# One transfer per half block for the parts of four tables, and VectorE's sums over whole blocks

## The chip, the cores and the metric

The kernel runs on one core of one Trainium2 chip. The metric is the device time of one execution in microseconds (us), from runs on the chip.

## The reference, cut to what matters

The model is two "macaron" layers on 4096 tokens of 256 values (2 sequences of 2048). The tokens stay in on-chip memory as `x`, 32 tiles of 128 tokens. In order:

```
x = x + 0.5 * moe32(layernorm(x))          # 32 experts, top 4, capacity 160  ("ffn0a")
x = x + gated_linear_attention(layernorm(x))                                # "attn0": project, attend
x = x + 0.5 * moe32(layernorm(x))                                           # "ffn0b"
x = x + 0.5 * moe8(layernorm(x))           # 8 experts, top 2               # "ffn1a"
x = x + recurrent_mixing(layernorm(x))                                      # "attn1"
x = x + 0.5 * moe8(layernorm(x))                                            # "ffn1b"
```

What the change touches is the end of each 32-expert layer: the outputs of the experts are scattered to the tokens, and each token's new value is the sum of its residual, the shared experts' output and up to four routed rows.

## The kernel before, in words

**The four tables.** A 32-expert layer collects its result in off-chip memory, in `sums`, which holds NTAB = 4 tables with one row of 256 float32 for each token. Table 0 starts with the residual, table 1 with the shared experts' output, two with zeros; the routed rows are then added by indirect transfers with addition (L737). The layer's result for a token is the sum of its four rows. A stage that follows, `project` after ffn0a and `ffn1` after ffn0b, needs that sum in `x`, so its engines load the parts and add them block by block. A block is BT = 4 tiles (512 tokens), and there are NB = 8 blocks. The parts of one block of all four tables are 4 x 512 x 1 KB = 2 MB.

**The class `Combine`** holds this work. Its buffer `parts` has room for exactly one block: two halves (2 tiles each) of four tables. Nothing is buffered twice: the parts of block b+1 may only be loaded once those of block b have been added.

- `sp_first(n)` (L1317) loads table n's part of block 0 at the end of the 32-expert layer, as soon as the last indirect additions to that table have landed; two transfers of 256 KB, one for each half. `dve_first(n)` (L1330) adds the tables one after another.
- `sp(b)` (L1323) is SyncE's part for block b: for each half it waits until VectorE has added that half of block b-1, then starts four transfers of 256 KB, one for each table. `sp(1)` still runs in the 32-expert layer, right behind `sp_first(3)`.
- `dve(j, half)` (L1347) is VectorE's part: one addition of 128x1024 elements, in which tables 0 and 1 take up tables 2 and 3 (L1352), one of 128x512 that writes `x` (L1361), and a 1-element memset behind a wait. Blocks 2 and 3 (LATE) have one 128x512 addition more (L1357 and L1359), since `x` holds the shared experts' output there.

**The stage `project`** runs `rounds_two_ahead` on VectorE. In round b it first adds the second half of block b+1 and takes that block's layernorm moments (L227, L232), then clips z (L1500), normalises block b+1 (L243, which TensorE's transposes at L276 wait for), makes the running sum (L1508), adds the first half of block b+2, and then multiplies the projections (L1518 to L1521).

**The stage `ffn1`** (name `ffn1a` where it follows the tables) runs `staged` rounds. A round works on up to five blocks at once: j2 (two ahead: parts and moments), j1 (transposes and router scores), j0 (gates), je (the experts' hidden values) and jy (the output). Its order on VectorE is written out by hand, in four steps m = 0 to 3. Step m holds `hidden(je, m, 0)` (the product silu x b, L2085), some of the gates' small operations, and `hidden(je, m, 1)` (L2090, product with the spread gate from `ps_c`). Between them lie: in m = 0 the first half's sum, in m = 1 `add(jy, 0)` (L2096), in m = 2 the second half's sum and the moments, in m = 3 `add(jy, 1)` and the last gate operation, which writes `split` (L2075).

TensorE's order in a round, also by hand: transposes of `split` (L2239), turned scores (L2230), `up(je, 1)` (L2249), `spread(je, 0)` (L2258, writes `ps_c`), `down(jy, 0)` (L2268), `up(je, 2)`, `spread(je, 1)`, transposes of j1 (L276), `up(je, 3)`, `spread(je, 2)`, `down(jy, 1)`, `score(j1)` (L2224), `spread(je, 3)`, `up(j0, 0)`. There is one `ps_c`, so `spread(je, m)` waits for the L2090 of the step before, and L2090 of step m waits for `spread(je, m)`. In rounds 0 and 1 of ffn1a the blocks 2 and 3 are added, in the next four, which run in a loop, the blocks 4 to 7.

## Time and profile before

| | |
|---|---|
| median of 3 runs (lowest, highest) | 1146.94 us (1146.87, 1148.68) |
| profiled execution, its own time | 1146.33 us |
| its span, first to last instruction | 1143.0 us |
| outside the span | 3.3 us |
| busy: TensorE, VectorE, ScalarE, GpSimd | 1020.0, 724.4, 556.5, 378.3 us |
| mean granted TensorE clock, share of full speed | 0.937 |
| transfers of table parts | 128 of 256 KB, median 3.6 us from issue to landing |
| stage `project` | about 249 to 366 us of the span |
| stage `ffn1a` | about 745 to 872 us of the span |

Times in the rows below are us from the start of the span. In a timeline row the first two numbers are the start and the duration, and brackets at its end hold the idle time of the engine before it and what ended that. PE is TensorE, DVE VectorE, ACT ScalarE, POOL GpSimd, SPq SyncE's queue of transfers. L12 is line 12 of the kernel.

### The profile page before, as it was taken

The page shows a single profiled execution, that of the slowest core. Times are in us where ns is not written, and L with a number is a line of the kernel's source. Part 1 is how long each engine was busy: PE and PEld are TensorE (multiplying, and loading weights), DVE is VectorE, ACT ScalarE, POOL GpSimd, SP SyncE. Part 2 cuts the span into 40 slices and gives each one's busy share as a digit, 9 for nine tenths or more (in the row PEclk, how much of TensorE's full clock was granted, in tenths as well). Part 3 has the DMA queues.
Part 4 walks back from the last instruction along what each step waited for, and adds up shares of the span by engine and source line. Part 5 has one row for each costly group of instructions (what it writes and reads, how often), then busy time and mean ns, then how long its engine had stood idle before and what let it go on. Part 6 is the DMA issues. An engine that isn't in the chain of part 4 may idle for free. (4 is left out here: it accounts for less than half of the span.)

```text
span 1143.0 us, 17155 instructions
## 1 busy us (share of the span) xinstructions
PE 1020.0 (89%) x5108; PEld 607.1 (53%) x5108; DVE 724.4 (63%) x2533; ACT 556.5 (49%) x1066; POOL 378.3 (33%) x448
## 2 busy tenths in 40 slices
PE   6999799969998899989998899867896999976997
PEld 4756566546664566656666566523333555642343
DVE  4588333157884476664797222378874899954885
ACT  6722233326665754549422333256664555425884
POOL 3006767800000233213017887311101355511110
PEclk9999899979999799989999999968888899997999
DMA  9849988854531702004429888664400000000012
GB/s 325 330 153 318 175 213 186 158 177 136 165 111 48 293 38 92 29 14 172 166 71 162 200 194 178 179 198 145 147 0 1 1 0 0 1 1 0 19 56 74
DMA packets 81126, 140.71 MB, mean 123 GB/s; under 512 B 17776, under 2 KB 48864, under 8 KB 78944
## 3 DMA queue, kind: packets, MB, share of 16 engines
q1 hardware_dynamic: 65696, 117.58, 29.7%
q0 software_dynamic: 15360, 22.29, 13.0%
q8 instruction: 32, 0.52, 0.2%
q14 instruction: 38, 0.31, 0.1%
HBM read 82.17 MB, written 58.72 MB: 123 GB/s over the span
## 5 line engine op out<-in xcount | busy, mean ns | idle before, releaser
L737 POOL DMA_INDIRECT ffn_sums<-ffn0a_xT,ffn0a_into x40 | 62.6, 1566 | 20.0 <-issue 8.7
L737 POOL DMA_INDIRECT ffn_sums<-ffn0b_xT,ffn0b_into x40 | 62.5, 1563 | 14.0 <-issue 8.9
L1769 POOL TENSOR_TENSOR attn_attend_state_m<-attn_attend_state,attn_attend_heads 128x512 f32<-128x512 f32 x15 | 19.1, 1272 | 87.4 <-DVE attn_attend_state L1811 81.8
L2627 PE MATMUL attn_ps_k<-attn_xk,mixing_wk 128*128 128x512 f32 (+1 forms) x96 | 46.7, 610 | 0.0
L1193 DVE TENSOR_TENSOR ffn0b_h<-ffn0b_sg,ffn0b_ps_b 128x160 f32<-128x160 f32 x32 | 10.3, 321 | 56.7 <-ACT ffn0b_sg L1028 56.6
L2632 PE MATMUL attn_ps_r<-attn_xr,mixing_wr 128*128 128x512 f32 (+1 forms) x96 | 45.2, 593 | 0.9 <-DVE attn_out L2496 0.9
L866 PE MATMUL ffn0b_ps_b<-ffn0b_early,main_x 128*128 128x160 f32 x256 | 42.2, 309 | 3.5 <-DMA main_x<-w_experts 3.1
L1193 DVE TENSOR_TENSOR ffn0a_h<-ffn0a_sg,ffn0a_ps_b 128x160 f32<-128x160 f32 x32 | 10.3, 321 | 54.9 <-ACT ffn0a_sg L1028 54.8
L888 PE MATMUL ffn0b_ps_b<-main_x,ffn0b_h 128*32 128x256 f32 (+2 forms) x144 | 44.2, 408 | 0.0
L2642 PE MATMUL attn_ps_y<-mixing_wv,attn_out 128*128 128x256 f32 (+1 forms) x192 | 43.0, 380 | 1.2 <-DVE attn_out L2496 1.2
L888 PE MATMUL ffn0a_ps_b<-main_x,ffn0a_h 128*32 128x256 f32 (+2 forms) x144 | 43.5, 403 | 0.0
L866 PE MATMUL ffn0a_ps_b<-ffn0a_early,main_x 128*128 128x160 f32 x256 | 42.3, 310 | 0.9 <-DMA main_x<-w_experts 0.9
L1790 DVE COPY_PREDICATED main_spare<-attn_attend_causal,attn_attend_ps_a 128x1024 f32<-128x1024 int32 x32 | 40.0, 1304 | 4.6 <-issue 3.0
L866 PEld LDWEIGHTS ffn0b_ps_b<-ffn0b_early,main_x 128*128 128x128 f32 x256 | 37.4, 193 | 9.0 <-DMA main_x<-w_experts 4.0
L2642 PEld LDWEIGHTS attn_ps_y<-mixing_wv,attn_out 128*128 128x128 f32 (+1 forms) x192 | 36.4, 190 | 10.1 <-issue 3.3
L866 PEld LDWEIGHTS ffn0a_ps_b<-ffn0a_early,main_x 128*128 128x128 f32 x256 | 37.6, 194 | 6.5 <-issue 3.8
L2486 DVE TENSOR_TENSOR_SCAN attn_st<-mixing_keep,attn_carry,attn_kr 128x512 f32<-128x512 f32 (+1 forms) x24 | 32.2, 1342 | 9.7 <-ACT attn_kr L2587 9.7
L1352 DVE TENSOR_TENSOR main_spare<-main_spare 128x1024 f32<-128x1024 f32 x28 | 34.1, 1216 | 5.4 <-PEq L618 5.4
L256 POOL TENSOR_TENSOR attn_head_ln_ve<-attn_head_ln_moments,attn_head_ln_eps 128x4 f32<-128x4 f32 x8 | 2.1, 266 | 104.1 <-DVE attn_head_ln_moments L232 104.1
L309 POOL TENSOR_TENSOR main_ln_ve<-main_ln_moments,main_ln_eps 128x4 f32<-128x4 f32 x8 | 2.0, 253 | 100.1 <-DVE main_ln_moments L232 100.1
L1811 DVE SCALAR_TENSOR_TENSOR attn_attend_state<-attn_attend_state,attn_decay,attn_attend_ps_s 128x256 f32<-128x256 f32 x32 | 13.9, 477 | 33.2 <-PE attn_attend_ps_s L1909 33.2
L1924 PE MATMUL attn_attend_ps_w<-attn_attend_wo,attn_attend_cent 128*128 128x256 f32 x128 | 31.5, 391 | 2.1 <-DVE attn_attend_cent L1805 2.1
(511 smaller groups left out, 2747.9 us busy)
## 6 DMA issues: line engine op xcount, KB each, us to landing
main_spare<-ffn_sums SPq DMA_DIRECT2D x128, 256.0 KB, 3.6
main_x<-w_experts SPq DMA_DIRECT2D x16, 1536.0 KB, 7.7
ffn_sums<-main_lent SPq DMA_DIRECT2D x36, 512.0 KB, 5.8
ffn_sums<-main_x SPq DMA_DIRECT2D x28, 512.0 KB, 4.1
ffn_rows<-ffn0a_early SPq DMA_DIRECT2D x8, 512.0 KB, 9.7
ffn_rows<-ffn0b_early SPq DMA_DIRECT2D x8, 512.0 KB, 2.8
x_out<-main_x SPq DMA_DIRECT2D x8, 512.0 KB, 2.9
main_x<-x_in SPq DMA_DIRECT2D x3, 1024.0 KB, 10.5
```

The lines of the kernel that those rows point to most:

```text
L737: g.indirect_dma_start(out=sums[:, :], out_offset=IndirectOffsetOnAxis(ap=into[:, at, j:j + 1], axis=0), in_=ys[:, n % NY, :], in_offset=N ...
L866: ins = mm(ps_b[:, p, j * CAP:(j + 1) * CAP], we[:, r, n, j, k * F:(k + 1) * F], xgT[:, k, e // ME % 2, e % ME].rearrange("p a b -> p (a b)"),
L888: ins = mm(ps_b[row:row + m, 2 + piece % 2, 0:D], eh[:, p, at:at + m], we[:, r, n, 2, :], start=True, stop=True)
L1193: v.tensor_tensor(eh[:, p, :], esg[:, p, :], ps_b[:, p, CAP:2 * CAP], ALU.mult).then_inc(eh_made, 1)
L1352: v.tensor_tensor(parts[:, half, 0:2], parts[:, half, 0:2], parts[:, half, 2:4], ALU.add)\
L1769: g.tensor_tensor(state_m[:], state[:], heads[:].unsqueeze(1).to_broadcast([P, 2, D]), ALU.mult).then_inc(s_masked, 1)
L1790: vec.copy_predicated(att[:, p, s].rearrange("p (r n) i -> p r n i", n=2), causal[:].unsqueeze(1).unsqueeze(1).to_broadcast([P, 4, 2, P]), ...
L1924: ins = mm(ps_w[:, s, :], cent[:, 1 - p, k, s, :], wo[:, k, :], start=k == 0, stop=k == KD - 1)
L2486: v.tensor_tensor_scan(st[0:rows, m % 2], keep[0:rows, m:m + 1].to_broadcast([rows, BN]), kr[0:rows, m % 2], carry[0:rows, p, m:m + 1], AL ...
L2627: ins = mm(ps_k[0:rows, m % 2], wk[:, k, at:at + rows], xk[:, p, k, :], start=k == 0, stop=k == KD - 1)
L2632: ins = mm(ps_r[0:rows, m % 2], wr[:, k, at:at + rows], xr[:, p, k, :], start=k == 0, stop=k == KD - 1)
L2642: ins = mm(ps_y[:, t, :], out[0:rows, p, m, t * P:(t + 1) * P], wv[0:rows, m, :], start=m == 0, stop=m == NMH - 1)
```

## The change

The four tables' parts of a half block are loaded by one transfer of 1 MB with a four-dimensional access pattern (`by_row`) in place of four of 256 KB. Both halves of block b are issued after one wait, for the whole block b-1 to be added. In `sp_first` the two transfers of a table become one of 512 KB. VectorE waits for both halves and adds whole blocks: 128x2048 elements, then 128x1024 (for blocks 2 and 3 twice), one memset. In `project` the whole sum of block b+2 stands where its first half stood. In `ffn1` it stands at the end of step m = 1, where the halves stood in m = 0 and m = 2.

```diff
+        self.by_row = sums.rearrange("(n r) d -> n r d", n=NTAB)[:, 0:T].rearrange("n (q t) d -> q n t d", q=P)
...
     def sp_first(self, n):
 
+        rows = tables(self.sums)[n][:, 0:BT].rearrange("q (h t) d -> q h t d", h=2)
+        self.nc.sync.dma_start(self.parts[:, :, n], rows).then_inc(self.first_landed[n], 16)
+
+    def sp(self, b):
+        self.nc.sync.wait_ge(self.added, 4 * b)
         for half in range(2):
-            tiles = slice(half * (BT // 2), (half + 1) * (BT // 2))
-            self.nc.sync.dma_start(self.parts[:, half, n], tables(self.sums)[n][:, tiles]).then_inc(self.first_landed[n], 16)
-
-    def sp(self, b):
-        for half in range(2):
-            self.nc.sync.wait_ge(self.added, 4 * (b - 1) + 2 * half + 2)
             tiles = slice(b * BT + half * (BT // 2), b * BT + (half + 1) * (BT // 2))
-            for n in range(NTAB):
-                self.nc.sync.dma_start(self.parts[:, half, n], tables(self.sums)[n][:, tiles]).then_inc(self.landed[half], 16)
+            self.nc.sync.dma_start(self.parts[:, half], self.by_row[:, :, tiles]).then_inc(self.landed, 16)
...
-    def dve(self, j, half):
...
+    def dve(self, j):
+
+        (b, p, i), v, parts = j, self.nc.vector, self.parts
+        rows = self.x[:, ds(b * BT, BT), :].rearrange("p (h t) d -> p h t d", h=2)
+        v.wait_ge(self.landed, 32 * b)
+        v.tensor_tensor(parts[:, :, 0:2], parts[:, :, 0:2], parts[:, :, 2:4], ALU.add).then_inc(self.added, 2)
+        v.wait_ge(self.added, 4 * b + 2)
         if isinstance(b, int) and b in LATE:
...
+            v.tensor_tensor(rows, parts[:, :, 0], rows, ALU.add).then_inc(self.late_step, 1)
+            v.wait_ge(self.late_step, LATE.index(b) + 1)
+            v.tensor_tensor(rows, parts[:, :, 1], rows, ALU.add).then_inc(self.added, 2)
         else:
-            v.tensor_tensor(rows, parts[:, half, 0], parts[:, half, 1], ALU.add).then_inc(self.added, 1)
-        v.wait_ge(self.added, 4 * b + 2 * half + 2)
+            v.tensor_tensor(rows, parts[:, :, 0], parts[:, :, 1], ALU.add).then_inc(self.added, 2)
+        v.wait_ge(self.added, 4 * b + 4)
         v.memset(self.waiter[:], 0.0)
...
-                    combine.dve((1, 1, 0), 0)
+                    combine.dve((1, 1, 0))
...
                     if following:
-                        combine.dve(following, 1)
...
                     if second:
-                        combine.dve(second, 0)
+                        combine.dve(second)
...
-                        if m == 0 and j2 and combine:
-                            combine.dve(j2, 0)
+                        if m == 1 and j2 and combine:
+                            combine.dve(j2)
                         if m == 2 and j2:
-                            if combine:
-                                combine.dve(j2, 1)
                             moments(j2)
```

## Rows read from the trace of the kernel before

**Rows 1.** TensorE's waits in four looped rounds: total us, times, longest us.

```profile
PE ffn1a_ps_g L2239 <- DVE ffn1a_split L2075: 6.1, 2, 3.4
```

**Rows 2.** Engines in two looped rounds: us busy, then PEclk (granted clock), DMA share, GB/s.

```profile
777.50:793.40 15.90, 13.38 (x56) 5.75 (x56) 13.09 (x51) 9.59 (x19) 2.19 (x6) 0.79 0.45 147
793.40:808.20 14.80, 12.11 (x56) 5.26 (x56) 13.12 (x50) 9.56 (x19) 1.70 (x4) 0.88 0.44 145
```

**Rows 3.** Timeline of VectorE in ffn1a, from the first to the third looped round.

```profile
781.15 0.69 DVE L2090 TENSOR_TENSOR ffn1a_h<-ffn1a_prod,ffn1a_ps_c 128x512 bf16<-128x512 bf16 x1 [1.07 <-PE ffn1a_ps_c L2258]
781.75 1.22 DVE L1352 TENSOR_TENSOR main_spare<-main_spare 128x1024 f32<-128x1024 f32 x1
...
784.01 0.43 DVE L2085 TENSOR_TENSOR ffn1a_prod<-ffn1a_silu,ffn1a_b 128x512 bf16<-128x512 bf16 x1
...
784.85 0.68 DVE L2090 TENSOR_TENSOR ffn1a_h<-ffn1a_prod,ffn1a_ps_c 128x512 bf16<-128x512 bf16 x1
...
786.99 0.69 DVE L2090 TENSOR_TENSOR ffn1a_h<-ffn1a_prod,ffn1a_ps_c 128x512 bf16<-128x512 bf16 x1 [0.45 <-PE ffn1a_ps_c L2258]
787.59 1.22 DVE L1352 TENSOR_TENSOR main_spare<-main_spare 128x1024 f32<-128x1024 f32 x1
...
789.69 0.42 DVE L227 BATCH_NORM_STATS2 main_ln_stats<-main_x 128x6 f32 x1
...
796.40 0.69 DVE L2090 TENSOR_TENSOR ffn1a_h<-ffn1a_prod,ffn1a_ps_c 128x512 bf16<-128x512 bf16 x1 [0.53 <-PE ffn1a_ps_c L2258]
...
800.10 0.68 DVE L2090 TENSOR_TENSOR ffn1a_h<-ffn1a_prod,ffn1a_ps_c 128x512 bf16<-128x512 bf16 x1
...
801.82 0.69 DVE L2090 TENSOR_TENSOR ffn1a_h<-ffn1a_prod,ffn1a_ps_c 128x512 bf16<-128x512 bf16 x1
...
811.77 0.69 DVE L2090 TENSOR_TENSOR ffn1a_h<-ffn1a_prod,ffn1a_ps_c 128x512 bf16<-128x512 bf16 x1 [1.07 <-PE ffn1a_ps_c L2258]
```

**Rows 4.** Timeline of TensorE, the second spread of the same two rounds.

```profile
784.36 0.39 PE L2258 MATMUL ffn1a_ps_c<-ffn1a_gate_t,main_pick 16*128 16x512 bf16 x1
...
798.82 0.39 PE L2258 MATMUL ffn1a_ps_c<-ffn1a_gate_t,main_pick 16*128 16x512 bf16 x1
```

**Rows 5.** Timeline of VectorE, second L2090 of the first round without a sum.

```profile
846.09 0.69 DVE L2090 TENSOR_TENSOR ffn1a_h<-ffn1a_prod,ffn1a_ps_c 128x512 bf16<-128x512 bf16 x1 [2.24 <-PE ffn1a_ps_c L2258]
```

**Rows 6.** Source view of L1361: ns min/median/max, first and last start, forms.

```profile
L1361 DVE TENSOR_TENSOR main_x<-main_spare x20: 691/692/694, 252.6 to 834.4; 128x512 f32<-128x512 f32 x12, 128x512 f32 x8
```

**Rows 7.** Source view of L1328, all eight transfers of block 1: after ffn0b, after ffn0a.

```profile
L1328 SPq DMA_DIRECT2D main_spare<-ffn_sums x8: 320/432/434, 734.4 to 737.6; - x8
...
DMA to landing us min/median/max: 2.6/4.4/5.9
...
L1328 SPq DMA_DIRECT2D main_spare<-ffn_sums x8: 320/432/435, 238.9 to 242.1; - x8
...
DMA to landing us min/median/max: 2.7/4.3/5.2
```

**Rows 8.** Timeline of VectorE in the first rounds of ffn1a.

```profile
745.13 1.22 DVE L1352 TENSOR_TENSOR main_spare<-main_spare 128x1024 f32<-128x1024 f32 x1 [5.35 <-PEq L618]
...
754.33 1.20 DVE L1352 TENSOR_TENSOR main_spare<-main_spare 128x1024 f32<-128x1024 f32 x1
...
762.88 0.19 DVE L2075 TENSOR_TENSOR ffn1a_split<-ffn1a_gate,ffn1a_split 128x32 bf16<-128x32 f32 x1
...
771.18 0.69 DVE L2090 TENSOR_TENSOR ffn1a_h<-ffn1a_prod,ffn1a_ps_c 128x512 bf16<-128x512 bf16 x1
```

**Rows 9.** Timeline of TensorE, transposes of `split` in round 0.

```profile
763.74 0.39 PE L2239 MATMUL ffn1a_ps_g<-main_ident,ffn1a_split 128*16 128x128 bf16 x4
```

**Rows 10.** Timeline of TensorE in `project`, waits between 270 and 350 us.

```profile
278.39 1.09 PE L276 MATMUL attn_project_ps_t<-main_con,attn_project_ln_xn 128*128 128x128 f32 x8 [0.39 <-DVE attn_project_ln_xn L243]
...
292.41 1.09 PE L276 MATMUL attn_project_ps_t<-main_con,attn_project_ln_xn 128*128 128x128 f32 x8 [0.45 <-DVE attn_project_ln_xn L243]
```

**Rows 11.** Timeline of VectorE at the end of ffn0a, the last table's addition.

```profile
238.16 1.29 DVE L1343 TENSOR_TENSOR main_x<-main_spare 128x512 f32<-128x512 f32 x2 [0.83 <-DMA main_spare<-ffn_sums]
```

More of the change, by code:

```diff
@@ L1309, in __init__ @@
             .rearrange("p (h n t d) -> p h n t d", h=2, n=NTAB, d=D)
+        self.by_row = sums.rearrange("(n r) d -> n r d", n=NTAB)[:, 0:T].rearrange("n (q t) d -> q n t d", q=P)
         self.waiter = sc.sb(f"{name}_waiter", [P, 1])
-        self.landed = [sc.sem(f"{name}_landed{half}") for half in range(2)]
+        self.landed = sc.sem(f"{name}_landed")
         self.added = sc.sem(f"{name}_added")
@@ L1333, in dve_first @@
         if n == 1:
-            v.wait_ge(self.first_landed[0], 32)
+            v.wait_ge(self.first_landed[0], 16)
         else:
             v.wait_ge(self.first_step, n - 1)
-        v.wait_ge(self.first_landed[n], 32)
+        v.wait_ge(self.first_landed[n], 16)
         if n < NTAB - 1:
@@ L1345, in dve_first @@
         v.memset(self.waiter[:], 0.0)
-    def dve(self, j, half):
-        (b, p, i), v, n, parts = j, self.nc.vector, BT // 2, self.parts
-        rows = self.x[:, ds(b * BT + half * n, n), :]
-        v.wait_ge(self.landed[half], 16 * NTAB * b)
-        v.tensor_tensor(parts[:, half, 0:2], parts[:, half, 0:2], parts[:, half, 2:4], ALU.add)\
-            .then_inc(self.added, 1)
-        v.wait_ge(self.added, 4 * b + 2 * half + 1)
+    def dve(self, j):
[4 more added lines that the diff above has]
+        v.wait_ge(self.added, 4 * b + 2)
         if isinstance(b, int) and b in LATE:
-            count = 2 * LATE.index(b) + half + 1
-            v.tensor_tensor(rows, parts[:, half, 0], rows, ALU.add).then_inc(self.late_step, 1)
-            v.wait_ge(self.late_step, count)
-            v.tensor_tensor(rows, parts[:, half, 1], rows, ALU.add).then_inc(self.added, 1)
-        else:
-            v.tensor_tensor(rows, parts[:, half, 0], parts[:, half, 1], ALU.add).then_inc(self.added, 1)
-        v.wait_ge(self.added, 4 * b + 2 * half + 2)
+            v.tensor_tensor(rows, parts[:, :, 0], rows, ALU.add).then_inc(self.late_step, 1)
+            v.wait_ge(self.late_step, LATE.index(b) + 1)
+            v.tensor_tensor(rows, parts[:, :, 1], rows, ALU.add).then_inc(self.added, 2)
+        else:
+            v.tensor_tensor(rows, parts[:, :, 0], parts[:, :, 1], ALU.add).then_inc(self.added, 2)
+        v.wait_ge(self.added, 4 * b + 4)
         v.memset(self.waiter[:], 0.0)
@@ L2125, in _ @@
                 if combine:
-                    combine.dve(number(1), 0)
-                    combine.dve(number(1), 1)
+                    combine.dve(number(1))
                 moments(number(1))
```

## The prediction

> **What bounds the kernel now.** The page came first: TensorE is busy 89% of the span, VectorE 63%, but the share is a mean over stages, so the two stages that the change touches were read one by one. The waits and the timeline of `project` show TensorE without a pause but for two short ones, both for VectorE's normalised block [rows 10]. In ffn1a it is the other way round. TensorE waits for `split`, the last thing VectorE makes in a round [rows 1], and VectorE hardly waits: in the round from 781.15 to 796.40 its waits in these rows are 0.45 and 0.53, in the next 1.07 [rows 3]. So a looped round, 15.25 and 15.37 long from one first L2090 to the next [rows 3], is VectorE's list of work plus what TensorE makes it wait. The question here is not how much work VectorE loses, but whether its order still covers those waits. The granted clock is 0.79 and 0.88 of full in these two rounds [rows 2]: TensorE falls to the lower of its two levels, 1.2 GHz, after each pause before `split`.
>
> **VectorE's work.** An addition of 128x1024 takes 1.22, one of 128x512 takes 0.692 [rows 6, 8], so 512 elements more cost 0.53, and 128x2048 comes to 1.22 + 2 x 0.53 = 2.28. In a looped round a half sum takes 2.26 with its gaps (781.75 to 784.01), the other 2.10 (787.59 to 789.69) [rows 3]; of 2.26 the two additions are 1.91, so gaps are 0.35. A whole sum is 2.28 + 1.22 + 0.35 = 3.85. That is 4.36 - 3.85 = 0.5 saved a block. By itself it would give 6 x 0.5 = 3 us in ffn1a.
>
> The Trainium skill ("VectorE: DVE Perf Modes", The TRN2 errata) puts the fixed term of such an operation at about 150 cycles. Two fewer of them and one memset in a block then save about 0.3 to 0.4 us, so by the page too the work shrinks; the sum here goes by the rows.
>
> **What the new order uncovers, in the four looped rounds.** Between the first and the second L2090 lie 3.70 in both rounds (781.15 to 784.85, 796.40 to 800.10) [rows 3], of which 2.26 are the half sum. The second L2090 also needs TensorE's second spread, which ends at 784.75 and 799.21 [rows 4], that is 3.60 and 2.81 after the first. Take the half sum out and VectorE needs only 1.44, but still can't go on before 3.65 or 2.85: most of what was removed here turns into waiting. The round without a sum shows that wait: 2.24 [rows 5]. The whole sum goes between the second and the third L2090, where the rows have 1.72 (800.10 to 801.82) without a wait: 1.72 + 3.85 = 5.6, and nothing waits there, as TensorE runs ahead. From the third L2090 to the next first, 9.41 and 9.95 lose the other half sum, 2.10. So:
> - first round: 3.65 + 5.6 + 7.31 = 16.56, against 15.25: +1.3;
> - second: 2.85 + 5.6 + 7.85 = 16.30, against 15.37: +0.9.
>
> Two pairs: +4.5, if the clock keeps its pattern. It may do better: the third spread's L2090 now comes late, so TensorE stops once before its fourth spread and once, shorter, before `split`, instead of up to 3.4 at one place [rows 1]. If every round had the better clock in both places, 2.85 + 5.6 + 7.31 = 15.76 against a mean of 15.31, four rounds: +1.8. I take the middle, +3.1. The lower bound is no waiting at all for the second spread: 1.44 + 5.6 + (7.31 or 7.85), which is -0.9 and -0.5, four rounds -2.8. The upper is +4.5.
>
> **The transfer, in rounds 0 and 1 of ffn1a.** `parts` holds one block, so a load starts only when the sum before it has ended. Before, each half went by itself and half of a load lay beside the other half's sum; now all of it lies behind. A block of 2 MB in eight transfers took 737.6 - 734.4 + 5.9 = 9.1, and 242.1 - 238.9 + 5.2 = 8.4 [rows 7]. The issues take 0.43 each, but the eighth landed 5.9 after its issue and the first 2.6: the data were behind, not the issues, so two issues in place of eight give little. I take 8.5 for the new pair.
> - The sum of block 1 starts at 745.13 [rows 8] and now takes some 3.6, to 748.7; block 2 lands at 757.2. VectorE wants it at about 754.9: at 754.33, where the first half's sum began [rows 8], plus the small operations of step m = 1 that now precede it, about 0.6 by what lies between product and second L2090 (784.01 to 784.85) [rows 3]. It waits 2.3. The sum of a late block is 2.28 + 1.22 + 1.22 and gaps of 0.1, 4.8 in place of 5.4. `split` was ready at 763.07 [rows 8] and comes at 764.8. TensorE wanted it at 763.74 [rows 9]: 0.7 of the loss falls into its slack and 1.1 stays.
> - Block 3's load starts at 762.0, lands at 770.5, and its sum ends at 775.3. The third L2090 comes at 775.8 instead of 771.18 [rows 8], but with no half sum (2.7 for a late block) behind it: 1.9 late in all.
>
> Each 0.1 of transfer time moves this by about 0.2: +1.7 at 8.4, +3.1 at 9.1, and nothing at 7.4 or less. From block 4 on, a round leaves 16 - 3.9 = 12 for a load: covered. Value +1.9, ends 0 and +3.1. The mixing weights' loads that SyncE issues behind block 3 come in its wake, and nothing needs them before ffn1a ends.
>
> **Where it gains.** In `project`, the half sum at the head of a round goes, so moments and normalised block come some 2 us earlier, and the two pauses of 0.39 and 0.45 [rows 10] vanish: -0.8 (ends 0 and -0.8). The sum before L1518 is longer by up to 2 us; L1518 to L1521 then come later, but TensorE asks for their result only in the next round, behind its projections. A round there is 292.41 - 278.39 = 14.0 [rows 10], or 13.2 without the pause and its start; 13.2 less 3.6 leaves 9.6 for a load, and 8.4 behind a late block: just enough. At the end of ffn0a, the last table's two transfers held VectorE 0.83 [rows 11]; one of 512 KB spares an issue of 0.43: -0.5 (ends 0 and -0.8). After ffn0b that addition did not wait for its transfer, so no gain there. `sp(1)` starts 0.6 later there, since it needs both halves added: at 735.0, plus 8.5 or 9.1, lands by 744.1, still before 745.13 [rows 8].
>
> **Sum.** -0.5 - 0.8 + 1.9 + 3.1 = +3.7 us. Every stage behind ffn1a starts when it ends, so the loss reaches the end. The profiled execution took 1146.33 (span 1143.0, 3.3 around it): 1150.0. It lies 0.6 under the median, so the median becomes 1146.94 + 3.7 = 1150.6.
>
> The Trainium skill speaks both ways on "DMA: Bandwidth & Descriptors". "Rules for kernel authors" wants a load issued early and its semaphore waited on late, which speaks against this change, and the rows of block 2 agree. "Bandwidth" wants transfers of at least 1 MiB, which speaks for it: with its 2.0 us plus bytes at 436 GB/s, two queued transfers of 1 MB would land in an estimated 6.8, not 8.5.
>
> **Rivals.**
> 1. The large transfers are faster. If the pair lands in under 7.4, the stall of rounds 0 and 1 is gone: -0.5 - 0.8 + 0 + 3.1 = +1.8, 1148.7, no change that can be told. For: each issue's own start and finish fall away. Against: the eight overlapped already [rows 7]. This is what the page's rule on size would do. 14%.
> 2. The clock evens out: the better level in every looped round (+1.8) and little stall (+0.3): +0.8, 1147.7, same. For: shorter pauses. Against: the clock fell in each of the rounds shown [rows 2], and the pauses are shorter, not gone. 18%.
> 3. The other side: TensorE keeps 2.4 GHz throughout, reaches its second spread in time and VectorE's saving arrives whole. Looped rounds -2.8, stall +0.3, the gains -1.3: -3.8, 1143.1, faster. It decides where the stretch from first to second L2090 falls under 15.31 - 5.6 - 7.58 = 2.1. The better row has 2.81 [rows 4]. 8%.
> 4. The four-dimensional transfer is slower, 10.5 a block: two more us cost four more in rounds 0 and 1, and `project` loses its gain: +8.5, 1155.4. 10%.
>
> My forecast: 50%, by itself 1148.5 to 1153.5. A measurement of this kernel can't tell less than about 0.2%, 2.3 us, from no change. Slower: forecast but for 0.03 of it, and rival 4, 0.57. Same: rivals 1 and 2 and that 0.03, 0.35. Faster: 0.08. The range, 1145.5 to 1154.8, leaves out rival 3 and half of rival 4.
>
> **What would show it.** In looped rounds: L2090 waits 1 to 2 us for `ps_c` at the second spread, 2.8 to 3.7 between first and second, 5.6 between second and third, rounds of 15.8 to 16.6. L1352 of 2048 elements at 2.28. In rounds 0 and 1: VectorE waits for the transfer, some 2 us and then 1. `project` without the two pauses. The prediction is wrong if that transfer stall is missing, if TensorE's second spread comes within 2.1, or if the looped rounds are under 15.3.

## The result, and the profile after

| | before | after |
|---|---|---|
| median (lowest to highest) of 6 runs | 1146.9 us (1143.84 to 1149.11) | 1152.09 us (1151.6 to 1154.58) |
| profiled execution, its own time | 1146.33 us | 1152.2 us |
| its span | 1143.0 us | 1149.0 us |
| mean granted TensorE clock | 0.937 | 0.935 |

The ratio is 1.0059 with a 95% interval of 1.0038 to 1.0080: slower, by 0.6%. The forecast was 1150.6 us, with a range of 1145.5 to 1154.8.

To see where the 6.0 us of span come from, the two traces are cut at the same instructions. The "lead-in" is the time from ffn1a's first sum to the first L2090 of the first looped round, the "loop" runs from there to the first L2090 of the first round without a sum. In the changed kernel the lines have other numbers: L2090 is L2086, `split` is written at L2071, the spread is L2251, the transposes of `split` L2232.

| piece of the span | before | after | difference |
|---|---|---|---|
| start to project's first operation of TensorE | 249.29 | 249.05 | -0.2 |
| to project's last projection (L1622, L1618) | 115.64 | 114.54 | -1.1 |
| to ffn0b's first operation of TensorE (attend) | 146.29 | 143.88 | -2.4 |
| to ffn1a's first sum (ffn0b) | 233.91 | 236.69 | +2.8 |
| ffn1a's lead-in | 36.02 | 38.18 | +2.2 |
| the loop | 61.19 | 67.26 | +6.1 |
| to the first L2090 of ffn1a's last round | 19.99 | 19.85 | -0.1 |
| to the end of the span | 280.67 | 279.55 | -1.1 |

The loop is where the time went. VectorE's timeline there, of the changed kernel, answers to [rows 3]:

```profile
782.34 0.69 DVE L2086 TENSOR_TENSOR ffn1a_h<-ffn1a_prod,ffn1a_ps_c 128x512 bf16<-128x512 bf16 x1 [0.64 <-PE ffn1a_ps_c L2251]
...
785.44 0.69 DVE L2086 TENSOR_TENSOR ffn1a_h<-ffn1a_prod,ffn1a_ps_c 128x512 bf16<-128x512 bf16 x1 [1.41 <-PE ffn1a_ps_c L2251]
...
786.65 2.28 DVE L1351 TENSOR_TENSOR main_spare<-main_spare 128x2048 f32<-128x2048 f32 x1
789.08 1.23 DVE L1358 TENSOR_TENSOR main_x<-main_spare 128x1024 f32 x1
...
791.03 0.69 DVE L2086 TENSOR_TENSOR ffn1a_h<-ffn1a_prod,ffn1a_ps_c 128x512 bf16<-128x512 bf16 x1
...
798.91 0.69 DVE L2086 TENSOR_TENSOR ffn1a_h<-ffn1a_prod,ffn1a_ps_c 128x512 bf16<-128x512 bf16 x1 [0.97 <-PE ffn1a_ps_c L2251]
...
802.26 0.69 DVE L2086 TENSOR_TENSOR ffn1a_h<-ffn1a_prod,ffn1a_ps_c 128x512 bf16<-128x512 bf16 x1 [1.84 <-PE ffn1a_ps_c L2251]
```

The half sum behind the first L2086 is gone, and at the second VectorE stands for 1.41 and 1.84 until TensorE's spread is there. The sum of a whole block is 2.28 and 1.23. From the second to the third L2086 it takes 5.59, and in the other three rounds 5.59 to 5.60. From the third to the next first it takes 7.88.

TensorE's timeline over the same stretch (pauses and second spreads) answers to [rows 4]:

```profile
785.02 0.38 PE L2251 MATMUL ffn1a_ps_c<-ffn1a_gate_t,main_pick 16*128 16x512 bf16 x1
...
791.87 0.37 PE L2251 MATMUL ffn1a_ps_c<-ffn1a_gate_t,main_pick 16*128 16x512 bf16 x1 [1.46 <-DVE ffn1a_h L2086]
795.41 0.58 PE L2232 MATMUL ffn1a_ps_g<-main_ident,ffn1a_split 128*16 128x128 bf16 x4 [2.20 <-issue]
...
801.84 0.39 PE L2251 MATMUL ffn1a_ps_c<-ffn1a_gate_t,main_pick 16*128 16x512 bf16 x1
```

It has two pauses in a round now, 1.46 before the fourth spread, which waits for the late third L2086, and 2.20 before the transposes of `split`. The kernel before had one in each looped round, of 2.42 to 2.68. Engines in the four looped rounds of the changed kernel, the columns as in [rows 2]:

```profile
782.34:798.91 16.57, 12.90 (x57) 5.67 (x57) 12.91 (x47) 9.94 (x21) 1.66 (x4) 0.81 0.40 137
798.91:815.70 16.79, 13.15 (x57) 5.69 (x57) 12.77 (x46) 9.44 (x20) 1.70 (x4) 0.80 0.37 126
815.70:832.65 16.95, 13.29 (x57) 5.77 (x57) 12.82 (x47) 9.51 (x20) 1.65 (x4) 0.80 0.37 124
832.65:849.60 16.95, 13.34 (x57) 5.77 (x57) 12.77 (x46) 9.44 (x20) 1.70 (x4) 0.80 0.00 0
```

The two windows of [rows 2] begin elsewhere in a round. Cut at the first L2090 like these, the first two rounds of the kernel before are:

```profile
781.15:796.40 15.25, 12.82 (x57) 5.47 (x57) 13.13 (x49) 9.42 (x20) 1.65 (x4) 0.84 0.42 139
796.40:811.77 15.37, 12.66 (x57) 5.54 (x57) 13.00 (x50) 9.73 (x20) 1.70 (x4) 0.83 0.42 138
```

The other two have 0.84 and 0.83 again. So the granted clock of a round falls from 0.83 or 0.84 to 0.80 or 0.81, and the rounds are longer: TensorE spends more time at 1.2 GHz in each.

VectorE in the lead-in of the changed kernel, against [rows 8]:

```profile
744.16 2.29 DVE L1351 TENSOR_TENSOR main_spare<-main_spare 128x2048 f32<-128x2048 f32 x1 [5.42 <-PEq L618]
...
756.04 2.29 DVE L1351 TENSOR_TENSOR main_spare<-main_spare 128x2048 f32<-128x2048 f32 x1 [2.48 <-DMA main_spare<-ffn_sums]
...
770.38 2.28 DVE L1351 TENSOR_TENSOR main_spare<-main_spare 128x2048 f32<-128x2048 f32 x1
...
775.89 0.69 DVE L2086 TENSOR_TENSOR ffn1a_h<-ffn1a_prod,ffn1a_ps_c 128x512 bf16<-128x512 bf16 x1
```

Its wait for block 2 is 2.48; for block 3 it doesn't wait. The source view of the load of block 2 in the changed kernel, against [rows 7]:

```profile
L1327 SPq DMA_DIRECT2D main_spare<-ffn_sums x2: 366/434/501, 747.8 to 748.2; - x2
...
DMA to landing us min/median/max: 5.4/6.6/7.7
```

From the first issue to the second landing: 748.2 - 747.8 + 7.7 = 8.1 for 2 MB. Over all 14 blocks loaded by such a pair it takes 8.1 to 9.5, in the mean 8.5. The timelines of TensorE in project and of VectorE at ffn0a's end, against [rows 10, 11]:

```profile
277.78 1.04 PE L276 MATMUL attn_project_ps_t<-main_con,attn_project_ln_xn 128*128 128x128 f32 x8
...
291.12 1.04 PE L276 MATMUL attn_project_ps_t<-main_con,attn_project_ln_xn 128*128 128x128 f32 x8
...
237.92 1.29 DVE L1342 TENSOR_TENSOR main_x<-main_spare 128x512 f32<-128x512 f32 x2 [0.93 <-DMA main_spare<-ffn_sums]
```

Project's two pauses are gone. The last table's addition still waits for its transfer, 0.93 in place of 0.83.

### The profile page after: what moved, and what is told of

It is laid out like the page before. It is cut to its first block and busy times, and to the rows that moved or that the text cites. A ratio compares the mean times of both kernels' runs of the same rounds, so it can differ in the third digit from the quotient of the medians.

```text
span 1149.0 us, 17032 instructions
## 1 busy us (share of the span) xinstructions
PE 1022.7 (89%) x5108; PEld 607.8 (53%) x5108; DVE 719.4 (63%) x2487; ACT 555.9 (48%) x1066; POOL 378.0 (33%) x448
## 5 line engine op out<-in xcount | busy, mean ns | idle before, releaser
L737 POOL DMA_INDIRECT ffn_sums<-ffn0b_xT,ffn0b_into x40 | 62.5, 1563 | 16.2 <-issue 9.5
L1351 DVE TENSOR_TENSOR main_spare<-main_spare 128x2048 f32<-128x2048 f32 x14 | 32.0, 2288 | 8.0 <-PEq L618 5.4
L2086 DVE TENSOR_TENSOR ffn1a_h<-ffn1a_prod,ffn1a_ps_c 128x512 bf16<-128x512 bf16 x32 | 21.9, 684 | 19.5 <-PE ffn1a_ps_c L2251 19.3
```

The costliest lines, as they stand in the source:

```text
L737: g.indirect_dma_start(out=sums[:, :], out_offset=IndirectOffsetOnAxis(ap=into[:, at, j:j + 1], axis=0), in_=ys[:, n % NY, :], in_offset=N ...
L1351: v.tensor_tensor(parts[:, :, 0:2], parts[:, :, 0:2], parts[:, :, 2:4], ALU.add).then_inc(self.added, 2)
L2086: v.tensor_tensor(h[:, p, m], prod[:, q], ps_c[:], ALU.mult).then_inc(h_made, 1)
```

## The experiments

All ratios are to the kernel before, from runs on the same chip, with their 95% intervals. The lead-in, the loop and the loop's granted clock are from each kernel's trace:

| kernel | ratio | lead-in | loop | clock in loop |
|---|---|---|---|---|
| before | 1 | 36.02 | 61.19 | 0.83 |
| changed | 1.0059 [1.0038, 1.0080] | 38.18 | 67.26 | 0.80 |
| loop_sum_first | 0.9956 [0.9937, 0.9975] | 38.15 | 56.08 | 0.94 |
| halves_at_m1 | 1.0069 [1.0039, 1.0099] | 37.15 | 68.74 | 0.80 |
| old_transfers | 1.0070 [1.0045, 1.0094] | 39.33 | 67.10 | 0.81 |
| large_transfers_alone | 1.0003 [0.9982, 1.0023] | 35.18 | 60.95 | 0.84 |
| filler_matmuls | 0.9975 [0.9956, 0.9994] | 39.28 | 57.13 | 1.00 |
| fillers_before_split | 0.9982 [0.9959, 1.0006] | 38.72 | 57.71 | 0.99 |
| fillers_before_spread | 1.0096 [1.0066, 1.0125] | 38.38 | 69.22 | 0.80 |
| before_with_fillers | 0.9951 [0.9922, 0.9980] | 36.95 | 57.30 | 0.97 |
| project_alone | 0.9971 [0.9950, 0.9991] | 35.71 | 61.24 | 0.83 |
| halves_then_whole | 0.9914 [0.9887, 0.9940] | 35.31 | 53.63 | 0.98 |

### Which part costs: the place, the size, the transfers

**loop_sum_first.** The changed kernel, with the whole sums of the looped rounds at the end of m = 0.

```diff
-                        if m == 1 and j2 and combine:
+                        if j2 and combine and m == (1 if isinstance(j2[0], int) and j2[0] in LATE else 0):
                             combine.dve(j2)
```

> The changed kernel, but in ffn1a the whole sum of blocks 4 to 7 (the four looped rounds) stands at the end of step m = 0, where it covers the wait for TensorE's second spread; blocks 2 and 3 stay at m = 1. Transfers and whole sums stay as changed. My theory (the place of the sum costs the time): first to second L2086 1.44 + 3.85 = 5.3 us, second to third 1.7 to 2.2, third to the next first 7.3 to 7.9, so rounds of 14.3 to 15.3 us instead of 16.6 to 17.0; the time falls by 6 to 9 us against the changed kernel, to 1143 to 1146 us, slightly faster than before. Rival (the whole-block wait and the late loads cost it): the loop stays at 67 us and the time at 1152 us. A second rival (the lower clock costs it, whatever the order): h2 to h1 stretches stay long, rounds of 16 us or more.

The ratio is 0.9956 and the loop 56.08. VectorE's timeline of this kernel:

```profile
811.60 0.69 DVE L2086 TENSOR_TENSOR ffn1a_h<-ffn1a_prod,ffn1a_ps_c 128x512 bf16<-128x512 bf16 x1
812.20 2.28 DVE L1351 TENSOR_TENSOR main_spare<-main_spare 128x2048 f32<-128x2048 f32 x1
814.63 1.23 DVE L1358 TENSOR_TENSOR main_x<-main_spare 128x1024 f32 x1
...
816.90 0.68 DVE L2086 TENSOR_TENSOR ffn1a_h<-ffn1a_prod,ffn1a_ps_c 128x512 bf16<-128x512 bf16 x1
818.62 0.69 DVE L2086 TENSOR_TENSOR ffn1a_h<-ffn1a_prod,ffn1a_ps_c 128x512 bf16<-128x512 bf16 x1
```

The sum lies where TensorE makes its second spread, no L2086 in these rows waits, and 5.30 + 1.72 takes the place of some 3.4 + 5.6. The lead-in, whose order is that of the changed kernel, stays at 38.15. So the loop's loss is in the place of the sum and not in its size.

The gain is larger than was expected, about 1% against the changed kernel, with rounds of 13.46 to 14.49. The order of the first two stretches gives 2.0 in the round shown. The other 1.4 come from the third stretch, which is 6.4 in three of the rounds, where 7.3 to 7.9 was expected; the granted clock is 1.00 in the second and third round and 0.87 and 0.88 in the others. This run thus changes the place and the clock together. In the first looped round the sum of block 4 also waits 0.98 for its load.

**halves_at_m1.** The kernel before, its transfers and half sums untouched, but both half sums at the end of m = 1.

```diff
-                        if m == 0 and j2 and combine:
+                        if m == 1 and j2 and combine:
                             combine.dve(j2, 0)
+                            combine.dve(j2, 1)
                         if m == 2 and j2:
-                            if combine:
-                                combine.dve(j2, 1)
```

> The kernel before with one edit: in ffn1a both half sums stand one after the other at the end of step m = 1; eight transfers, half sums and per-half waits as before. Theory (place): the looped rounds lengthen as in the changed kernel, by 1.3 to 1.8 us each, plus 0.5 for the work that half sums cost more: rounds of 17 to 17.4 us, loop 68 to 70 us against 61.2, and little loss in rounds 0 and 1 since the first half still loads early; 1153 to 1156 us in all. Rival (single load behind the whole sum): rounds stay at 15.3 us and the time at 1147 us.

The ratio is 1.0069, the loop 68.74. That is the loss of the changed kernel, from the place alone, with none of the other edits. From the second to the third L2090 it takes 6.10 in place of the changed kernel's 5.6: the whole sum is worth 0.5 a round, as was reckoned. Here VectorE doesn't wait for a transfer in ffn1a, and still the lead-in is 37.15, 1.1 more than before. That much of a longer lead-in can come from the place alone.

**old_transfers.** The changed kernel with eight transfers of 256 KB after its one wait.

```diff
-            self.nc.sync.dma_start(self.parts[:, half], self.by_row[:, :, tiles]).then_inc(self.landed, 16)
+            for n in range(NTAB):
+                self.nc.sync.dma_start(self.parts[:, half, n], tables(self.sums)[n][:, tiles]).then_inc(self.landed, 16)
...
-        v.wait_ge(self.landed, 32 * b)
+        v.wait_ge(self.landed, 32 * NTAB * b)
```

> The changed kernel with eight transfers of 256 KB for a block in place of two of 1 MB, all behind the one wait for the whole block before. Theory: the data set the landing, not the issues, so the block lands 8.4 to 9.1 us after its first issue against 8.1, the sum of block 2 waits 2.7 to 3.5 us instead of 2.5, and the time is that of the changed kernel plus 0 to 2 us (1152 to 1154). Rival (the four-dimensional transfer is slow): block 2 lands earlier and the time falls by 2 us or more.

The ratio is 1.0070, and its interval holds the changed kernel's 1.0059. VectorE's timeline and the source view of the eight loads of block 2, of this kernel:

```profile
754.32 2.29 DVE L1352 TENSOR_TENSOR main_spare<-main_spare 128x2048 f32<-128x2048 f32 x1 [3.26 <-DMA main_spare<-ffn_sums]
```

```profile
L1328 SPq DMA_DIRECT2D main_spare<-ffn_sums x8: 327/432/436, 745.0 to 748.3; - x8
...
DMA to landing us min/median/max: 2.9/4.4/6.0
```

By these rounded figures the load takes 748.3 - 745.0 + 6.0 = 9.3, by the trace's own 9.2: 1.05 more than by two transfers, and just above the expected 9.1. The wait grows by 0.8 and the lead-in by 1.15. Block 2 is an unfavourable case: over all 14 blocks the eight take 8.3 to 9.7, in the mean 8.7 against 8.5.

**large_transfers_alone.** The kernel before with one transfer of 1 MB for each half, and everything else left.

```diff
...
-            for n in range(NTAB):
-                self.nc.sync.dma_start(self.parts[:, half, n], tables(self.sums)[n][:, tiles]).then_inc(self.landed[half], 16)
+            self.nc.sync.dma_start(self.parts[:, half], self.by_row[:, :, tiles]).then_inc(self.landed[half], 16)
...
-        v.wait_ge(self.landed[half], 16 * NTAB * b)
+        v.wait_ge(self.landed[half], 16 * b)
```

> The kernel before with one edit: each half block is loaded by one transfer of 1 MB; half sums, their places and the wait for each half as before. Theory: the loads were covered before, so nothing changes: within 0.2% of 1146.9 us, looped rounds 15.3 us, no wait of VectorE for a table part in ffn1a. Rival (large transfers help by themselves): faster by 1 us or more. Rival (they collide with other loads or come in bursts that slow other engines): slower by 2 us or more.

The ratio is 1.0003. VectorE waits for no load in ffn1a, before or here, so what the transfers gain isn't seen. The lead-in of 35.18 is 0.8 shorter than before, at a granted clock of 0.74 in place of 0.69; why the clock differs there was not tested. The size of the transfers is no part of the loss.

### Why the loop costs twice the forecast: the clock

The remaining question was whether the lower clock makes the rounds long, or only comes with them. Extra matmuls whose result nobody needs can tell: they fill TensorE's pauses and give VectorE no other work.

**filler_matmuls.** The changed kernel with ten extra matmuls before the transposes of `split` and eight before the fourth spread, in rounds with a block two ahead and one in the experts' step. They write an unused half of the gates' psum bank; their result isn't used.

```diff
...
+                def fill(n):
+                    for _ in range(n):
+                        mm(ps_f[:], ident16[:], w2[:, 0, :], start=True, stop=True)
...
+                    if j2 and je and combine:
+                        fill(10)
                     if je:
                         gates(je)
...
+                    if j2 and je and combine:
+                        fill(8)
                     if je:
                         spread(je, 3)
```

> The changed kernel with extra work: in each ffn1a round that has a block two ahead and one in the experts' step, TensorE gets ten more matmuls (128x128 weights, 256 columns) before its transposes of split and eight more before the fourth spread, into an unused half of the gates' psum bank; their result isn't used. They fill the two places in which TensorE paused in the looped rounds. Theory (the four looped rounds cost 6.1 us and not 3.1 because TensorE, with two pauses, is at the lower clock for a longer part of each round): the granted clock of the loop rises, the stretch from first to second h product falls from 3.1-3.5 to some 2.5-3.0, a looped round from 16.8 to 15.6-16.2, and the time falls by 2 to 5 us against the changed kernel, to a ratio to before of 1.001 to 1.004. Rival (the order alone costs it, the clock does nothing to the chain between the engines): rounds stay at 16.6 to 16.9 or grow by what the extra matmuls hold back, ratio 1.006 or above.

With more work the kernel becomes faster than the changed one by some 0.8% (0.9975 against 1.0059), and faster than the kernel before. A round of it, engines as above:

```profile
793.37:807.67 14.30, 12.62 (x74) 6.29 (x74) 12.91 (x47) 9.30 (x20) 1.70 (x4) 1.00 0.45 148
```

VectorE's h products in that round:

```profile
793.37 0.67 DVE L2088 TENSOR_TENSOR ffn1a_h<-ffn1a_prod,ffn1a_ps_c 128x512 bf16<-128x512 bf16 x1
795.68 0.69 DVE L2088 TENSOR_TENSOR ffn1a_h<-ffn1a_prod,ffn1a_ps_c 128x512 bf16<-128x512 bf16 x1
...
801.28 0.69 DVE L2088 TENSOR_TENSOR ffn1a_h<-ffn1a_prod,ffn1a_ps_c 128x512 bf16<-128x512 bf16 x1
...
807.67 0.69 DVE L2088 TENSOR_TENSOR ffn1a_h<-ffn1a_prod,ffn1a_ps_c 128x512 bf16<-128x512 bf16 x1
```

At a granted clock of 1.00 first to second is 2.31 (3.1 to 3.5 in the changed kernel), second to third 5.60 as in the changed kernel, third to next first 6.39 (7.8 to 7.9). So the lower clock costs 1.0 in the one stretch and 1.45 in the other, some 2.5 in each of four rounds: 67.26 becomes 57.13. The expectation was right in its direction and much too small: it had rounds of 15.6 to 16.2 and a ratio above 1, and the rounds are 14.15 to 14.4. It took the clock's part of the loss for less than it is. The lead-in grew by 1.1 to 39.28, so the gain came in spite of it.

**before_with_fillers.** The control: the kernel before with eighteen such matmuls before the transposes of `split`, where its one long pause was.

```diff
...
+                    if j2 and je and combine:
+                        fill(18)
                     if je:
                         gates(je)
```

> The control for the run with extra matmuls: the kernel before, its sums and transfers untouched, with eighteen extra matmuls of the same kind (result unused) before the transposes of split, where its one long pause was. Theory (the lower clock is the bigger part of a round's length in either kernel, and the change only made it fall in more rounds): the granted clock of the loop rises from 0.80-0.88 to near 1.00, the stretch from third h product to the next first falls from 9.4 and 9.95 to 8.3-8.9, a round from 15.3 to 14.2-14.7, the loop from 61.2 to 57-58.5, ratio to before 0.996 to 0.998. With the clock up, both orders then take nearly the same loop (changed order with extra matmuls: 57.1). Rival (the order of before is bound by VectorE's own list and has nothing to win from the clock): rounds stay at 15.2 to 15.4 or grow, ratio 1.000 or above.

It gains too: the loop is 57.30, as expected, and the ratio 0.9951, a little better than expected. One round of it:

```profile
798.94:812.84 13.90, 12.48 (x73) 6.12 (x72) 12.99 (x51) 9.00 (x20) 1.70 (x4) 1.00 0.47 151
```

With the clock held up in both, the two orders' loops are 57.13 and 57.30. The fourth looped round ends in a round that has no block two ahead and so no extra matmuls. In the control its pause there is 2.65 and the round 15.23, at a clock of 0.89; in the changed order the pause is 2.14 and the clock stays at 1.00. The first three rounds are 14.21, 13.90 and 13.96 in the control, and 14.15, 14.30 and 14.40 in the changed order. So of the 6.1 us between the kernels' loops the order by itself accounts for some 0.3 a round, as far as rounds with extra matmuls tell; the rest shows only where the clock falls.

**fillers_before_split** and **fillers_before_spread.** The changed kernel with the ten matmuls alone, and with the eight alone.

> The changed kernel with only the ten extra matmuls before the transposes of split (result unused). It had two pauses a round, 2.2 us there and 1.5 before the fourth spread. Theory (either pause alone leaves the clock up, together they bring it down, so filling half of one is enough): clock of the loop near 1.00, rounds of 14.2 to 14.8, loop 57 to 60. Rival (each pause matters by itself): the clock falls in every round or every second one, loop 60 to 66, ratio to before 1.000 to 1.005.

> The changed kernel with only the eight extra matmuls before the fourth spread (result unused). Theory (together, as above): clock near 1.00, loop 57 to 60. Rival (the longer pause, before the transposes of split, decides, and it is open here): clock 0.80 to 0.88 in the loop, rounds 15.5 to 16.8, loop 62 to 67, ratio to before 1.001 to 1.006.

A round of the first, then a round of the second:

```profile
794.53:808.84 14.31, 11.64 (x66) 5.60 (x66) 12.92 (x47) 9.30 (x20) 1.70 (x4) 1.00 0.43 148
```

```profile
795.18:812.59 17.41, 14.60 (x64) 6.41 (x65) 12.78 (x46) 9.56 (x20) 1.70 (x4) 0.79 0.36 122
```

TensorE's waits in the loop of the first, then of the second (total us, times, longest):

```profile
PE ffn1a_ps_c L2253 <- DVE ffn1a_h L2088: 5.4, 4, 1.4
PE ffn1a_ps_gf L2234 <- DVE ffn1a_split L2073: 3.2, 3, 1.1
PE ffn1a_ps_gf L2234 <- issue: 2.1, 1, 2.1
```

```profile
PE ffn1a_ps_gf L2234 <- issue: 6.5, 3, 2.2
PE ffn1a_ps_gf L2234 <- DVE ffn1a_split L2073: 2.2, 1, 2.2
PE ffn1a_ps_c L2253 <- DVE ffn1a_h L2088: 1.9, 4, 0.5
```

Half of the pause before `split` filled is enough: the loop is 57.71 with pauses of 1.4 and 1.1. The 2.1 in its list is the pause at the end of the fourth round, where nothing is filled. With the other filled instead, at pauses of 2.2 and 0.5, the clock stays at 0.80 and the loop grows to 69.22. For the first kernel the theory "together" held. For the second its rival did, but for the size: the ratio, 1.0096, and the loop are above what either expected, and from first to second h product it takes 3.8 to 4.1 in place of 3.1 to 3.5; why that stretch grew was not tested. So it is the pause before `split`, and not the one that the change added, whose filling brings the clock up. It is also the longer of the two, and it got ten matmuls where the other got eight; which of these decides was not separated.

### The parts of it that are good

**project_alone.** The kernel before with transfers of 1 MB for each half and whole sums in project only; ffn1a adds halves as before.

```diff
...
-                    combine.sp(b)
+                    combine.sp(b, whole=True)
...
-                    combine.dve((1, 1, 0), 0)
+                    combine.dve_whole((1, 1, 0))
...
-                        combine.dve(following, 1)
...
-                        combine.dve(second, 0)
+                        combine.dve_whole(second)
```

> The kernel before with transfers of 1 MB per half block and with whole sums in project only; ffn1a as before. Theory: project loses its two pauses and 1.1 us, ffn1a keeps its lengths of before (prologue 35 to 36, loop 60.9 to 61.2), ratio 0.998 to 1.000 (-0.8 to -1.3 us, near what can be told from no change). Rival (the pauses' end is paid back in the next stage, which waits for something else): ratio 1.000 with the attend stage longer by as much as project is shorter.

Project is 114.3, that is 1.3 shorter, and ffn1a keeps its loop of 61.24. The ratio, 0.9971, is a larger gain (some 3.3 us) than was expected. The rest may be in attend, which wasn't touched: in this trace it takes 142.28 from its first operation of TensorE to ffn0b's first, against 144.69. Engines in attend's last 20 us, in the kernel before and in this one:

```profile
491.20:511.20 20.00, 16.54 (x116) 10.58 (x113) 9.74 (x16) 7.95 (x12) 1.27 (x1) 0.91 0.00 1
```

```profile
482.80:502.80 20.00, 16.52 (x132) 10.63 (x131) 10.91 (x18) 8.96 (x15) 1.28 (x1) 1.00 0.00 1
```

The granted clock is 0.91 there and 1.00 here. Over the traces of the twelve kernels attend takes one of three lengths: 144.68 or 144.69 in all four with project as before; in the eight with whole sums there, 142.28 or 142.29 in four, 143.94 or 143.97 in two, 144.67 or 144.68 in two. In the last 20 us the clock is 1.00 in the four shortest and 0.91 or 0.92 in the other eight, so it sets 142.3 apart, but not 143.9 from 144.7. What decides isn't shown. The length goes with the clock in project's last 10 us, which is 1.00 in five of the six longest and 0.94 to 0.97 in the six shorter; the sixth long one has 0.91, and no run changed this alone. Each kernel has one trace, so how often a kernel has which length stays open. Project itself starts between 244.6 and 249.5 in these traces, and before it only the end of ffn0a differs between the kernels, so a few microseconds in one trace need be no effect of a change.

**halves_then_whole.** The version that the runs point to: transfers of 1 MB for each half, whole sums in project; in ffn1a half sums where they were for the blocks 1 to 3, and for the looped blocks 4 to 7 a whole sum at the end of m = 0.

```diff
...
-                        combine.sp(b)
+                        combine.sp(b, whole=b > 4)
...
+                        looped = j2 and combine and not isinstance(j2[0], int)
-                        if m == 0 and j2 and combine:
+                        if m == 0 and looped:
+                            combine.dve_whole(j2)
+                        elif m == 0 and j2 and combine:
                             combine.dve(j2, 0)
...
-                            if combine:
+                            if combine and not looped:
                                 combine.dve(j2, 1)
```

> The kernel before with transfers of 1 MB per half block; project sums whole blocks as in the changed kernel; in ffn1a the blocks 1 to 3 are summed by halves in the places of before, and the blocks 4 to 7, in the loop, whole at the end of step m = 0. Theory (the change's loss has two parts, the load laid bare in rounds 0 and 1, and the place of the sum in the looped rounds, and its gains lie in project and in the shorter work): project 1.1 shorter than before, from ffn1a's first VectorE operation to the first looped h product 35.2 to 36.2 (before 36.0, changed 38.2), the loop 55.5 to 58 (with the whole sum at m = 0 in every round: 56.1), span 1135 to 1138, ratio 0.991 to 0.995, that is 1 to 3 us under the run with the whole sum at m = 0 alone. Rival (a later stage or a lower clock takes it back): same as that run, ratio 0.9955 or above, with the prologue at 36 and the loop or the stages behind it longer.

1133.9 us median (1133.2 to 1137.43), against 1144.3 for the kernel before on that chip: 0.9914, faster than both. A round of it, and VectorE's timeline in the round that follows:

```profile
788.94:802.34 13.40, 10.64 (x56) 4.62 (x56) 12.67 (x48) 9.30 (x20) 1.70 (x4) 1.00 0.47 158
```

```profile
802.34 0.69 DVE L2106 TENSOR_TENSOR ffn1a_h<-ffn1a_prod,ffn1a_ps_c 128x512 bf16<-128x512 bf16 x1
802.95 2.28 DVE L1353 TENSOR_TENSOR main_spare<-main_spare 128x2048 f32<-128x2048 f32 x1
805.38 1.23 DVE L1360 TENSOR_TENSOR main_x<-main_spare 128x1024 f32 x1
...
807.64 0.68 DVE L2106 TENSOR_TENSOR ffn1a_h<-ffn1a_prod,ffn1a_ps_c 128x512 bf16<-128x512 bf16 x1
```

The loop is 53.63, below what was expected (55.5 to 58); the clock is 0.93 in its first round and 1.00 in the other three, where loop_sum_first had two rounds below 0.9 and a wait for a load. The lead-in is 35.31 and the ratio 0.9914, both as the theory had them. VectorE is busy 12.67 of 13.40: the round is nearly its list of work. Against the 14.30 of filler_matmuls, whose clock is 1.00 too, the place of the sum is still worth some 0.9 a round, extra matmuls included.

## Why the prediction was right, and where it was off

The direction and the places were right, and so were the mechanisms in the main; the time, 1152.1, lies 1.5 us above the forecast and inside both its ranges. That is closer than the terms deserve, and in part luck. In the trace the four terms make 0 - 1.1 + 2.2 + 6.1 = +7.2, not +3.7, and stages that I had left alone gave back about 1 (the table of pieces); the medians differ by 5.2, the traces by 6.0.

- **A whole sum takes 3.85, and saves 0.5 a block.** Right: 2.28, 1.22 or 1.23, second to third 5.59 to 5.60 for a forecast of 5.6; halves_at_m1 shows the 0.5 a round.
- **The freed time between the first and the second L2090 turns into waiting.** Right: waits of 1.41, 1.84, 1.97 and 2.03, and 3.1 to 3.54 in all, for a forecast of 2.85 to 3.65.
- **Looped rounds, +3.1, at most +4.5.** This is the term that was mis-sized: it measured +6.1. The step that failed is "It may do better", by which I took the middle between the better clock everywhere and the old pattern. I let the two rounds of the old pattern be the bounds, and there was a third case, the worse third stretch in each round: it was 7.81 to 7.88 in all four, not 7.31 and 7.85 in turn. The first round came out at 16.57, as I had it for its kind (16.56), and none was better; the other three, 16.79 to 16.95, lie above the 15.8 to 16.6 that I had named. The 0.79 and 0.88 that I read as the clocks of two rounds came from windows that begin elsewhere; cut at the first L2090 the rounds have 0.84 and 0.83, so the old pattern had no round at a better clock. The pauses' total also didn't shrink. TensorE's waits for `split` in the loop were 10.2 before; now 8.7 for `split` and 5.9 for the fourth spread make 14.6. I had called this "shorter pauses" and taken that for a reason to expect a better clock. The 3.4 of [rows 1] lies ahead of the first looped round's first L2090.
- **The transfer stall, +1.9.** Right in sum (+2.2) and in its first part (2.48 for 2.3). The wait for block 3 (some 1) didn't come: its load landed in 8.4, 1.05 before VectorE was there, which had waited 0.97 and 0.84 for spreads just ahead of it, at 767.42 and 769.77, with the granted clock at 0.50 from 764 to 772. And halves_at_m1, where VectorE waits for no load in ffn1a, has a lead-in 1.1 longer than before. So about half of the +2.2 may come from the place of block 3's sum and not from its load; no run separates the two. The price of the load was 8.1 and 8.4 for 8.5 assumed, and 9.2 for block 2 where eight transfers did it after one wait.
- **Project, -0.8.** Measured -1.1, with both pauses gone, as described; in project_alone -1.3. Attend's -2.4 was not in the sum, and isn't shown to be an effect of the change.
- **The end of ffn0a, -0.5.** Wrong: nothing. The one issue that is spared is made up by a transfer of 512 KB landing later than the second of 256 KB did; the addition waits 0.93 for 0.83.
- **Stages that don't touch the tables** moved as well: attend by -2.4, ffn0b by +2.8. Over the twelve traces ffn0b takes from 233.9 to 236.8, and those with before's project and loads of 256 KB have 233.91, 236.20 and 236.41. So the start of ffn1a at 744.16 in place of 745.13 isn't the sum of the two gains that I had put there, though it looks like it.

The rivals. **Large transfers are faster:** they are, by 1.05 us at block 2 and 0.2 in the mean of 14 blocks, and never below the 7.4 at which the stall goes. The 2.0 us plus bytes at 436 GB/s of the Trainium skill ("DMA: Bandwidth & Descriptors", Anatomy of one DMA), a fit for transfers that GpSimd issues, led to an estimate of 6.8 for this pair of SyncE's; the trace has 8.1, and the measurement decides. **The clock evens out** to the better level: the rounds evened out to the worse third stretch, at 0.80 and 0.81. **TensorE stays at 2.4 GHz:** not by itself, but filler_matmuls is that case, made by hand. Its loop gains 4.1 against before, and I had put 2.8 for it, with the deciding point at a first stretch under 2.1. It is 2.31 there, and the gain comes from the third stretch, 6.4, for which I had left 7.58. **The four-dimensional transfer is slower,** 10.5 a block: no, 8.1 to 9.5.

The Trainium skill ("TensorE: Matmul & The Clock Gate", A second HAM failure mode: psum-queue depth-cycling) says that frequent short idling of TensorE between groups of matmuls makes its clock switch back and forth, and that the throughput suffers although many matmuls run at full speed. The trace agrees: no pause in the changed kernel's looped rounds is over 2.2, and the granted clock is 0.80, between the two levels of 0.50 and 1.00.

## What to carry to other kernels

Where TensorE pauses in each round of a loop, its clock is a term of its own: take the longest stretches seen before in every round as the upper end, not the pattern seen before, and test with extra matmuls in the pauses whether the clock or the order sets a round. Cut the windows of two kernels at the same instruction before comparing their clocks. Merged work saves little by itself, and what counts is that it stands where the other engine needs the time anyway: the same 3.85 us are worth -5.1 in the loop at m = 0 and +6.1 at m = 1. A single buffer loaded in halves keeps half of its load beside the other half's work, and where the cover is short that is worth more than larger transfers: here a wait of 2.5 against about 1 us of a load.

## What the runs showed of the hardware that was not expected

- Eighteen matmuls of extra work in a round make it 2.5 us shorter in the changed kernel, at a granted clock of 1.00 in place of 0.80, and about 1.3 in the kernel before, at 1.00 in place of 0.83 and 0.84. In the trace each is 273 ns, but they overlap: the eight together take 1.05 us, the ten 1.25.
- Which pause is filled matters. With 1.4 and 1.1 left the clock is 1.00, with 0.5 and 2.2 it is 0.79. In halves_then_whole TensorE's pauses are up to 1.8 and 0.6, and it is 1.00 at a busy time of only 10.64 in 13.40, while in the changed kernel it is 0.80 at 13.15 in 16.79. So the share of busy time alone doesn't order these rounds: a matmul at the lower clock is busy for longer (in the changed kernel the same spread takes 0.38 at 785.02 and 0.60 at 798.27).
- A stage whose code and inputs were the same, attend, had three lengths 1.7 and 0.7 us apart. The shortest has a clock of 1.00 in its last 20 us, both others 0.91 or 0.92.
- One transfer of 512 KB took 4.8 from its issue, two of 256 KB issued 0.4 apart 4.6 from the first issue. Two of 1 MB took 8.1 to 9.5 us, in the mean 8.5, where eight of 256 KB issued after the same wait took 8.3 to 9.7, in the mean 8.7.
